# New orders for the step lists of four engines in a hybrid Mamba and attention block

### What does this kernel compute?

```python
x = L0_attn_a_x                                # (16, 512, 128) fp32
x = x + mamba(_layernorm(x))                   # "m" in the lists
x = x + ffn(_layernorm(x))                     # "a": attention and experts, first pass
x = x + linear_attention(_layernorm(x))        # "l"
x = x + ffn(_layernorm(x))                     # "c": the same weights, second pass

# mamba: depthwise convolution, softplus dt, and over t for 256 channels x 16 states
h = exp(dt_t * A) * h + dt_t * B_t * x_t       # 16 scans of length 512 per channel
y_t = sum(h * C_t)                             # then y + Dp*xc, times silu(z), times out_proj_w

# ffn
h = _rmsnorm(x, gamma1)
q = h @ Wq + bq
k, v = split((h @ Wdown + bdown) @ Wup + bup)
att = softmax(q_t . k_t / sqrt(8))             # per token, 16 heads against 16 heads
x = x + (att @ v) @ Wo + bo
h2 = _rmsnorm(x, gamma2)
gate = softmax(h2 @ Wg + bg)                   # 8 experts, all of them computed
return x + einsum('btd,edf,bte->btf', h2, We, gate)

# linear_attention: q, k = elu(.)+1, k normalised per head, (q k^T) v, Wo, residual, layernorm
```

### What does the change do?

The four lists `POOL_PLAN`, `VECTOR_PLAN`, `SCALAR_PLAN` and `TENSOR_PLAN` get new orders. Each list has the same names as before; the functions behind the names are not touched. The diff is cut to the start, to the end of the scans with a0 and a1, and to c0 and c1.

```diff
 POOL_PLAN
-m0.rstd m1.rstd m0.pick m1.taps:0 m1.taps:1 ...
+m0.rstd m0.pick m1.rstd m1.taps:0 m1.taps:1 ...
-m1.w:7 m1.w:8 m1.w:9 m1.w:10 m1.w:11 a0.rstd_ln a0.qk:2 m1.w:12 m1.w:13 m1.w:14 m1.w:15 a0.qk:3 a0.pv:0 a0.pv:2
+m1.w:7 m1.w:8 a0.rstd_ln a0.qk:2 m1.w:9 m1.w:10 a0.qk:3 m1.w:11 m1.w:12 m1.w:13 m1.w:14 m1.w:15 a0.pv:0 a0.pv:2 a1.rstd
 VECTOR_PLAN
-m0.norm m0.taps m1.norm m0.taps1 m0.rows m0.weights m0.xc:0 m0.xc:1 m0.bc m1.xc:0 m0.z:0 m0.z:1 m0.s:0 m0.s:1
-m0.bc_low m1.xc:1 m1.z:0 m0.dt:0 m0.dt:1 m0.u:0 m0.u:1 m0.bx:0 m1.z:1 m0.scan:0 m0.bx:1 m0.scan:1 m0.bx:2 m0.scan:2
+m0.norm m0.taps m1.norm m0.taps1 m0.weights m0.xc:0 m0.xc:1 m0.rows m0.bc m0.bc_low m0.s:0 m0.z:0 m0.z:1 m0.s:1 m1.xc:0
+m0.dt:0 m0.dt:1 m0.u:0 m0.u:1 m0.bx:0 m0.scan:0 m1.z:0 m0.bx:1 m0.scan:1 m1.xc:1 m0.bx:2 m0.scan:2 m1.z:1 m0.scan:3
...
-a0.pv:1 a0.pv:3 a1.norm a0.sum:1 a0.sum:2 a0.total a0.o a0.norm2 a0.logits a0.gate a1.qk:0 a1.score:0 a1.shift:0
-a1.score:1 a1.shift:1 a1.qk:3 a1.pv:0 a1.shift:2 a1.score:3 a1.shift:3 a0.y:0 a0.y:1 a1.total l0.norm a1.pv:3 a1.sum:1
+m1.scan:13 a0.shift:1 m1.scan:14 m1.scan:15 a0.score:2 a0.shift:2 a0.score:3 m1.gate a0.shift:3 a0.pv:1 a0.pv:3 a1.norm
+a0.sum:1 a0.sum:2 a0.total a0.o a1.qk:0 a1.qk:3 a0.norm2 a0.logits a0.gate a1.score:1 a1.score:0 a1.shift:0 a1.shift:1
+a1.score:3 a1.pv:0 a1.shift:2 a1.shift:3 a1.total a0.y:0 a0.y:1 l0.norm a1.pv:3 a1.sum:1 a1.sum:3 a1.o l0.k l0.k_rstd
...
-a1.y:0 a1.y:1 l1.norm l0.out l0.xl c0.norm l1.k l1.k_rstd l1.q l1.v c0.qk:0 c0.qk:1 l1.kv c0.shift:0 c0.score:1
-c0.shift:1 c0.shift:2 c0.pv:2 l1.out l1.xl c0.shift:3 c1.norm c0.pv:3 c0.sum:2 c0.sum:3 c0.total c0.o c1.qk:0 c1.qk:1
+l0.xl c0.norm l1.k l1.k_rstd l1.q l1.v c0.qk:0 c0.qk:1 l1.kv c0.score:1 c0.shift:0 c0.shift:1 l1.out l1.xl c1.norm
+c0.shift:2 c0.shift:3 c0.pv:2 c0.pv:3 c0.sum:2 c0.sum:3 c0.total c0.o c1.qk:0 c1.qk:1 c1.score:1 c0.norm2 c1.shift:0
 SCALAR_PLAN
-m0.nrm m0.nT m0.tap m1.nrm m0.rows_hi m1.nT m0.conv:0 m0.conv:1 m1.tap:0 m1.tap:1 m0.dt_low m0.bc m0.z:0 m0.z:1
-m1.conv:0 m0.abs:0 m0.bc_mid m0.abs:1 m0.exp:0 m1.z:0 m0.exp:1 m1.conv:1 m0.s2:0 m0.s2:1 m0.rates m0.decay:0 m1.z:1
+m0.nrm m0.nT m0.z:0 m0.tap m0.rates m0.rows_hi m1.nrm m0.gains m0.conv:0 m1.nT m0.conv:1 m1.tap:0 m0.bc m0.dt_low
+m0.z:1 m0.bc_mid m0.abs:0 m0.exp:0 m0.abs:1 m1.conv:0 m0.exp:1 m0.s2:0 m0.s2:1 m1.tap:1 m0.bt m1.z:0 m0.decay:0 m0.ut:0
...
-m1.decay:14 m1.bu:15 m1.decay:15 a0.prob:0 a0.prob:1 a0.prob:2 a0.v a0.prob:3 m1.xa a1.scaled a1.nrm a1.hT a0.oT
-a1.lat a0.x1 a0.squares a0.x1T a1.q a1.k a0.gate a1.v a0.gated:0 a0.gated:1 a0.gated:2 a0.gated:3 a0.gated:4 a1.prob:0
+m1.decay:14 m1.decay:15 a0.prob:1 a0.prob:2 a0.prob:3 m1.xa a1.scaled a1.hT a1.lat a1.q a1.k a0.oT a0.x1 a0.squares
+a0.x1T a1.nrm a0.gate a1.v a0.gated:0 a0.gated:1 a0.gated:2 a0.gated:3 a0.gated:4 a0.gated:5 a1.prob:0 a1.prob:1
 TENSOR_PLAN
-m0.turn m0.bias:0 m0.xi m0.conv:0 m1.turn m1.xi:0 m1.xi:1 m0.xp m0.z:0 m0.z:1 m0.dt:0 m0.dt:1 m1.z:0 m1.z:1 m1.xp
+m0.turn m0.bias:0 m0.z:0 m0.xi m0.conv:0 m1.turn m1.xi:0 m0.xp m0.z:1 m0.dt:0 m0.dt:1 m1.xi:1 m0.b:0 m0.bt m1.z:0
...
-m1.but:15 m1.y:12 m1.y:13 m1.y:14 m1.y:15 a0.v m1.out a0.sum:0 a0.sum:3 a1.turn a1.lat a0.o a0.base1 a0.proj a1.q
+m1.y:12 m1.y:13 m1.y:14 m1.y:15 m1.out a0.sum:0 a0.sum:3 a1.turn a1.lat a1.q a1.k a0.o a0.base1 a0.proj a0.x1turn a1.v
```

More of the change, by code:

```diff
@@ L41 @@
 POOL_PLAN = """
-m0.rstd m1.rstd m0.pick m1.taps:0 m1.taps:1 m0.w:0 m0.w:1 m0.w:2 m0.w:3 m0.w:4 m0.w:5 m0.w:6 m0.w:7 m0.w:8 m0.w:9
-m0.w:10 m0.w:11 m0.w:12 m0.w:13 m1.u:1 m0.w:14 m0.w:15 m1.w:0 m1.w:1 m1.y:0 m1.w:2 m1.w:3 m1.w:4 m1.w:5 a0.rstd m1.w:6
-m1.w:7 m1.w:8 m1.w:9 m1.w:10 m1.w:11 a0.rstd_ln a0.qk:2 m1.w:12 m1.w:13 m1.w:14 m1.w:15 a0.qk:3 a0.pv:0 a0.pv:2
-a1.rstd a1.rstd_ln a0.xx1 a0.rstd2 a1.qk:1 a1.qk:2 a0.share:2 a0.share:3 a0.share:4 a1.pv:1 a1.pv:2 l0.xb l0.rstd
-a1.rstd2 a1.xx1 a1.share:0 a1.share:1 a1.share:2 a1.share:3 a1.share:5 a1.share:7 l1.xb l1.rstd l0.out_rstd c0.rstd
@@ L47 @@
-c0.rstd_ln c0.qk:2 c0.qk:3 c0.pv:0 c0.pv:1 l1.out_rstd c1.rstd c1.rstd_ln c1.qk:2 c1.qk:3 c0.rstd2 c1.pv:0 c1.pv:1
-c1.pv:3 c0.xx1 c0.share:3 c0.share:5 c1.rstd2 c0.share:7 c1.xx1 c1.share:0 c1.share:1 c1.share:2 c1.share:3 c1.share:5
+m0.rstd m0.pick m1.rstd m1.taps:0 m1.taps:1 m0.w:0 m0.w:1 m0.w:2 m0.w:3 m0.w:4 m0.w:5 m0.w:6 m0.w:7 m0.w:8 m0.w:9
+m0.w:10 m1.u:1 m0.w:11 m0.w:12 m0.w:13 m0.w:14 m0.w:15 m1.w:0 m1.w:1 m1.y:0 m1.w:2 m1.w:3 m1.w:4 a0.rstd m1.w:5 m1.w:6
+m1.w:7 m1.w:8 a0.rstd_ln a0.qk:2 m1.w:9 m1.w:10 a0.qk:3 m1.w:11 m1.w:12 m1.w:13 m1.w:14 m1.w:15 a0.pv:0 a0.pv:2 a1.rstd
@@ L49 @@
+a1.rstd_ln a1.qk:1 a0.rstd2 a0.xx1 a1.qk:2 a0.share:2 a0.share:3 a0.share:4 a1.pv:1 a1.pv:2 l0.rstd a1.rstd2 l0.xb
+a1.xx1 a1.share:0 a1.share:1 a1.share:2 a1.share:3 a1.share:5 a1.share:7 l1.rstd l0.out_rstd l1.xb c0.rstd c0.rstd_ln
+c0.qk:2 c0.qk:3 l1.out_rstd c0.pv:0 c1.rstd c1.rstd_ln c0.pv:1 c1.qk:2 c1.qk:3 c0.rstd2 c1.pv:0 c1.pv:1 c1.pv:3 c0.xx1
+c0.share:3 c0.share:5 c0.share:7 c1.rstd2 c1.xx1 c1.share:0 c1.share:1 c1.share:2 c1.share:3 c1.share:5
 """
 VECTOR_PLAN = """
-m0.norm m0.taps m1.norm m0.taps1 m0.rows m0.weights m0.xc:0 m0.xc:1 m0.bc m1.xc:0 m0.z:0 m0.z:1 m0.s:0 m0.s:1
@@ L57 @@
-a0.score:0 a0.shift:0 m1.scan:14 m1.scan:15 a0.score:1 a0.shift:1 a0.score:2 a0.shift:2 m1.gate a0.score:3 a0.shift:3
-a0.pv:1 a0.pv:3 a1.norm a0.sum:1 a0.sum:2 a0.total a0.o a0.norm2 a0.logits a0.gate a1.qk:0 a1.score:0 a1.shift:0
-a1.score:1 a1.shift:1 a1.qk:3 a1.pv:0 a1.shift:2 a1.score:3 a1.shift:3 a0.y:0 a0.y:1 a1.total l0.norm a1.pv:3 a1.sum:1
-a1.sum:3 a1.o l0.k l0.q l0.k_rstd a1.norm2 a1.logits a1.gate a1.gated:0 a1.gated:1 a1.gated:2 l0.v l0.kv a1.gated:7
-a1.y:0 a1.y:1 l1.norm l0.out l0.xl c0.norm l1.k l1.k_rstd l1.q l1.v c0.qk:0 c0.qk:1 l1.kv c0.shift:0 c0.score:1
@@ L62 @@
-c0.shift:1 c0.shift:2 c0.pv:2 l1.out l1.xl c0.shift:3 c1.norm c0.pv:3 c0.sum:2 c0.sum:3 c0.total c0.o c1.qk:0 c1.qk:1
-c1.score:1 c1.shift:0 c0.norm2 c1.shift:1 c1.score:3 c0.logits c0.gate c1.shift:2 c1.shift:3 c1.sum:0 c1.total c1.pv:2
-c1.sum:2 c1.sum:3 c1.o c1.norm2 c1.logits c1.gate c1.gated:0 c1.gated:1 c1.gated:3 c0.y:0 c0.y:1 c1.gated:7 c1.y:0
-c1.y:1
+m0.norm m0.taps m1.norm m0.taps1 m0.weights m0.xc:0 m0.xc:1 m0.rows m0.bc m0.bc_low m0.s:0 m0.z:0 m0.z:1 m0.s:1 m1.xc:0
+m0.dt:0 m0.dt:1 m0.u:0 m0.u:1 m0.bx:0 m0.scan:0 m1.z:0 m0.bx:1 m0.scan:1 m1.xc:1 m0.bx:2 m0.scan:2 m1.z:1 m0.scan:3
@@ new lines @@
+m0.scan:4 m1.bc m0.bx:5 m0.scan:5 m1.s:0 m0.scan:6 m0.scan:7 m1.dt:0 m0.bx:8 m1.s:1 m0.scan:8 m0.scan:9 m1.dt:1
+m0.scan:10 m0.bx:11 m0.scan:11 m0.scan:12 m1.u:0 m0.scan:13 m0.bx:14 m0.scan:14 m1.bc_low m0.scan:15 m1.scan:0 m1.bx:1
+m1.scan:1 m0.gate m1.scan:2 m1.scan:3 m0.rows_low m1.bx:4 m1.scan:4 a0.norm m1.scan:5 m1.scan:6 m1.bx:7 m1.scan:7
+m1.scan:8 m1.scan:9 m1.bx:10 m1.scan:10 a0.qk:0 a0.qk:1 a0.score:0 m1.scan:11 m1.scan:12 a0.shift:0 m1.bx:13 a0.score:1
+m1.scan:13 a0.shift:1 m1.scan:14 m1.scan:15 a0.score:2 a0.shift:2 a0.score:3 m1.gate a0.shift:3 a0.pv:1 a0.pv:3 a1.norm
@@ new lines @@
+a0.sum:1 a0.sum:2 a0.total a0.o a1.qk:0 a1.qk:3 a0.norm2 a0.logits a0.gate a1.score:1 a1.score:0 a1.shift:0 a1.shift:1
+a1.score:3 a1.pv:0 a1.shift:2 a1.shift:3 a1.total a0.y:0 a0.y:1 l0.norm a1.pv:3 a1.sum:1 a1.sum:3 a1.o l0.k l0.k_rstd
+a1.norm2 a1.logits a1.gate a1.gated:0 a1.gated:1 a1.gated:2 l0.q l0.v l0.kv a1.gated:7 a1.y:0 a1.y:1 l1.norm l0.out
+l0.xl c0.norm l1.k l1.k_rstd l1.q l1.v c0.qk:0 c0.qk:1 l1.kv c0.score:1 c0.shift:0 c0.shift:1 l1.out l1.xl c1.norm
+c0.shift:2 c0.shift:3 c0.pv:2 c0.pv:3 c0.sum:2 c0.sum:3 c0.total c0.o c1.qk:0 c1.qk:1 c1.score:1 c0.norm2 c1.shift:0
@@ L66 @@
+c1.shift:1 c1.score:3 c0.logits c0.gate c1.shift:2 c1.shift:3 c1.sum:0 c1.total c1.pv:2 c1.sum:2 c1.sum:3 c1.o c1.norm2
+c0.y:0 c0.y:1 c1.logits c1.gate c1.gated:0 c1.gated:1 c1.gated:3 c1.gated:7 c1.y:0 c1.y:1
 """
 SCALAR_PLAN = """
-m0.nrm m0.nT m0.tap m1.nrm m0.rows_hi m1.nT m0.conv:0 m0.conv:1 m1.tap:0 m1.tap:1 m0.dt_low m0.bc m0.z:0 m0.z:1
-m1.conv:0 m0.abs:0 m0.bc_mid m0.abs:1 m0.exp:0 m1.z:0 m0.exp:1 m1.conv:1 m0.s2:0 m0.s2:1 m0.rates m0.decay:0 m1.z:1
-m0.bt m1.dt_low m0.ut:0 m0.ut:1 m0.decay:1 m0.decay:2 m1.bc m0.bu:3 m0.decay:3 m1.abs:0 m0.bu:4 m1.exp:0 m0.decay:4
@@ L71 @@
[L71 to L75, removed]
@@ L76 @@
-m1.decay:14 m1.bu:15 m1.decay:15 a0.prob:0 a0.prob:1 a0.prob:2 a0.v a0.prob:3 m1.xa a1.scaled a1.nrm a1.hT a0.oT
-a1.lat a0.x1 a0.squares a0.x1T a1.q a1.k a0.gate a1.v a0.gated:0 a0.gated:1 a0.gated:2 a0.gated:3 a0.gated:4 a1.prob:0
-a1.prob:1 a0.gated:5 a0.gated:6 a0.gated:7 a1.prob:2 a1.prob:3 l0.nrm l0.nT l0.k_exp l0.q_exp a1.oT l0.k_sq a1.x1
-a1.squares a1.x1T a1.gate a1.gated:3 a1.gated:4 a1.gated:5 a1.gated:6 l0.kvo l1.nrm l1.nT c0.scaled l1.k_exp l1.q_exp
-l1.k_sq c0.hT c0.nrm c0.lat c0.q c0.k c0.v c0.prob:0 c0.prob:1 l1.kvo c0.prob:2 c0.prob:3 c1.scaled c1.nrm c1.hT
@@ L81 @@
-c1.lat c1.q c1.k c0.oT c1.v c0.x1 c0.squares c0.x1T c1.prob:0 c1.prob:1 c0.gate c0.gated:0 c1.prob:2 c1.prob:3
```

(34 more changed lines are left out.)

### What does the profiler show before the change?

One profiled execution on the slowest core, in us unless ns is written; L12 is line 12 of the kernel. 1 busy time (PEld: TensorE's weight loads), 2 busy tenths in 40 slices (PEclk: granted clock), 3 DMA queues, 4 the chain that ended last, 5 costly groups with the idle time before them and its releaser, 6 DMA issues. The chain is left out here.

```text
span 325.2 us, 4164 instructions; the slowest of 8 cores (322.0 to 325.2 us)
## 1 busy us (share of the span) xinstructions
PE 270.9 (83%) x1380; PEld 179.6 (55%) x1380; DVE 261.9 (81%) x397; ACT 190.1 (58%) x450; POOL 213.1 (66%) x127
## 2 busy tenths in 40 slices
PE   8974689889788899977687998778588897999895
PEld 3331244444354444632484896668256796889583
DVE  5535989999999999999994599975639799999551
ACT  2598779989869789761224862454265105526453
POOL 2335046787868898798980899217733963699574
PEclk9996659999999999999997999999959999999999
DMA  6803102343203333400000000000000000000002
GB/s 137 247 1 94 41 12 74 78 97 99 68 33 99 65 99 95 92 8 2 0 0 2 0 1 2 0 0 3 0 0 2 0 0 2 1 2 1 0 3 65
DMA packets 8341, 12.37 MB, mean 38 GB/s; under 512 B 950, under 2 KB 3638, under 8 KB 8192
## 3 DMA queue, kind: packets, MB, share of 16 engines
q1 hardware_dynamic: 8320, 12.11, 14.5%
...
## 5 line engine op out<-in xcount | busy, mean ns | idle before, releaser
L650 POOL TENSOR_TENSOR weighed<-hs,c_sb 128x1024 f32<-128x1024 f32 x32 | 77.8, 2440 | 32.4 <-DVE hs L846 28.9
L1248 PE MATMUL bank<-q_arena,early 128*128 128x128 f32 (+2 forms) x376 | 78.1, 359 | 10.7 <-DVE q_arena L788 5.8
L846 DVE TENSOR_TENSOR_SCAN hs<-d_a,bank 128x1024 f32<-128x1024 f32 x32 | 72.4, 2279 | 2.1 <-POOL weighed L650 1.3
L1248 PE MATMUL bank<-weighed,early 128*128 128x512 f32 x124 | 59.7, 606 | 8.9 <-POOL weighed L650 8.0
L1248 PEld LDWEIGHTS bank<-q_arena,early 128*128 128x128 f32 x376 | 53.5, 193 | 23.3 <-issue 12.5
L1248 PEld LDWEIGHTS bank<-late,q_arena 128*128 128x128 f32 x388 | 47.5, 195 | 8.8 <-issue 3.4
L1248 PE MATMUL bank<-late,q_arena 128*128 128x128 f32 (+1 forms) x388 | 49.3, 278 | 2.7 <-ACT q_arena L1224 1.6
L1125 ACT ACTIVATE d_a<-q_arena,middle 128x511 f32<-128x511 f32 x64 | 42.1, 710 | 8.9 <-DVE hs L846 6.6
L1248 PEld LDWEIGHTS bank<-weighed,early 128*128 128x128 f32 x124 | 21.5, 189 | 35.2 <-POOL weighed L650 17.8
L1237 ACT ACTIVATE q_arena<-bank,q_gate 128x128 f32<-128x128 f32 x96 | 26.2, 390 | 14.2 <-PE bank L1248 12.8
L1143 ACT ACTIVATE b_u<-q_arena 128x256 f32<-128x256 f32 x80 | 33.6, 494 | 1.0 <-PE bank L1373 0.9
...
## 6 DMA issues: line engine op xcount, KB each, us to landing
...
```

What stands on the lines that cost most here:

```text
L650: pool.tensor_tensor(weighed[:, k % 2, :, :], hs[:, k % 2, :, :], c_sb[:, k % C_SLOTS, None, :].broadcast_to([P, HALVES, TOK]), ALU.mult) \
L846: dve.tensor_tensor_scan(hs[:, k % 2, :, :].rearrange("p h t -> p (h t)"), d_a[:, k % 2, :, :].rearrange("p h t -> p (h t)"), input_of(g). ...
L1248: return pe.matmul(out, lhsT, rhs, start=start, stop=stop)
```

### How fast was the old version?

| | before |
|---|---|
| time, median of 3 runs (lowest to highest) | 328.55 us (327.27 to 329.4) |
| span of the profiled execution, slowest core | 325.2 us |
| spans of the 8 cores | 322.0 to 325.2 us |
| TensorE (PE) busy | 270.9 us, 83% |
| VectorE (DVE) busy | 261.9 us, 81% |
| GpSimd (POOL) busy | 213.1 us, 66% |
| ScalarE (ACT) busy | 190.1 us, 58% |

### Faster or slower?

New time over old: 1.0063, so slower.

The changed kernel takes 329.98 us (median of 9 runs, 329.12 to 332.62) beside 328.53 us for the kernel before. The ratio is 1.0063 with a 95% interval of 1.0035 to 1.0091, so the new orders make it a little slower. On the chips of the later experiments some or all cores were granted a lower TensorE clock for a long stretch; so each ratio there is to runs of the kernel before on the same chip, and lengths of stretches are compared among cores at full clock unless it is said otherwise.

What follows compares the result with a forecast made beforehand. VectorE was to set the state-space stage's pace, then dependency chains through four engines the end. Gains of about 3, 2 to 3 and about 2 us sum to 7 to 8; five and a half kept: 323 us, range 317 to 329.

Steps and rivals of the forecast that it cites:

- The sum: The whole kernel: idle time gained at the start, in the first attention pass and at c0's scores, 7 to 8 us together.
- five and a half: The whole kernel: the us of gain kept from 7 to 8, as part would vanish in other waits.
- The start: Ahead of the first scan: second-sequence z and tanh steps moved later gain about 3 us, lasting to the scans' end.
- The wait for ScalarE that the sum was built on: Before the first scan: VectorE waits 2.14 us while ScalarE does the second sequence's z (1.11 waiting, 0.60 work).
- 0.7 us of such work: Before the first scan: VectorE's second z, estimated at 0.7 us, put behind that scan and counted as gain.
- a1's products in a0's wait: First attention pass: two a1 products, 2.28 us each, fill a0's norm2 wait on VectorE, gaining 2 to 3 us.
- the 4.4 us: First attention pass: the shorter of norm2's two waits for ScalarE's squares (10.3 us together), taken to be a0's.
- c0's scores: At c0's peaks, which wait 2.2 us for TensorE: a 2.29 us reduction first and l1's output earlier gain about 2 us.
- The way it could end slower: At a1's products: a late k holds VectorE perhaps twice 2.28 us, delaying a0's gate and experts; 333 us, no chance given.

### Why was the prediction wrong?

The forecast was 323 us, 1.7% faster; the kernel became 0.63% slower (interval 0.35 to 0.91%).

**The main cause.** The main cause of the slower kernel is that VectorE stands still beside GpSimd in one step of the new order, 4.1 us with what follows. The sum took every step's length from the trace before, and let only idle time change. That step of it failed: the lengths changed. The last four operations of l1's final step read two tensors in SBUF. The new order lets GpSimd start a product of 4.07 us on c0's first tile of values at the same moment, and they stand still until it ends: 4.88 us in place of 1.14. c1's normalization and its whole chain follow. With the first input moved to PSUM and no order touched, the four took 1.13 us beside the same product, and the stretch from l1's norm to the end fell from 93.37 to 89.29 us. About 2.6 of these 4.1 us are the stop itself; the other 1.5 came with a fall of TensorE's clock behind it, for on the one core where the stop came without that fall the stretch took 91.91 us. On the cores at full clock of one chip the median span was 324.9 us for the kernel before, 326.8 for the changed one and 322.6 with the input in PSUM: without the stop the new orders gain 2.3 us there. Where some cores had a lower clock, these set the time: the ratio to the kernel before was 1.0015 (0.9993 to 1.0038) with the input in PSUM, and on a like chip 1.0178 for the changed kernel. With two products in a row the four took 8.69 us and the ratio was 1.0269. In the kernel before, where this step meets no product, the same edit gave 0.9983 (0.9961 to 1.0004).

The stop doesn't explain the whole miss. Without it the gain is 2.3 us and not five and a half; most of the rest was lost in the scans, as told below.

The Trainium skill's page "SBUF — State Buffer", section "Who interferes with whom", says that a VectorE instruction with two SBUF inputs contends with a GpSimd instruction that reads SBUF, that the ports they share are an exclusive lock, where issue order decides who blocks, and that one with at most one SBUF input, outside the two-port modes, doesn't contend. These traces agree in all three: 4.88 us beside a product of 4.07; GpSimd's weighing of the states at 3.25 us where VectorE began first, beside 2.36 in the median; and 1.13 us with one input in PSUM.

**The start: about 3 us, which should reach the end of the scans.** The first scan did begin 2.75 us earlier (medians of the cores). But VectorE's idle time ahead of it fell by 1.4 us only, from 16.1 to 14.7. The wait for ScalarE that the sum was built on was mis-sized: VectorE stood 2.14 us in it on the profiled core and 1.5 in the median, and the two steps of that kind still wait 1.3 us between them. The other 1.3 us are VectorE's own work, three steps of the second sequence of 0.66 to 0.67 us each put behind the scan's start, less what steps ahead of it grew. On an engine that is full that isn't a gain. The forecast counted 0.7 us of such work as one and reasoned that VectorE's fullness would carry the lead; fullness is what cancels it. By a0's output the lead had become a lag of 1.65 us. From the first scan to a0's output VectorE was busy 129.9 us in place of 125.3, with no more idle time than before. About 2.0 us of this is the moved work; the rest is steps with two SBUF inputs that grew: the one that makes the low parts of the weight rows (`m0.rows_low`) from 1.08 to 2.84 us, one dt step from 2.12 to 4.16. How much of this could be won back stays open. With the low rows made in 1.08 us where GpSimd was idle, another step met GpSimd on four of six cores and the stretch stayed at 133.80 us, beside 133.34; on the two where none did it took 132.06 and 132.07.

**a1's products in a0's wait: 2 to 3 us.** The gain came: from a0's output to l1's norm it took 54.82 us instead of 57.53, 2.71 us less. But the wait was the wrong one. a0's norm2 was the longer of the two, as the kernel before shows on the profiled core, and the 4.4 us were c1's, which are still there:

```profile
180.41 0.16 DVE L977 TENSOR_REDUCE q_var<-q_g_sum 128x4 f32<-128x8 f32 x1 [5.88 <-ACT q_arena L1219]
```

In the changed kernel the two products and the wait ahead of them stand in its place, 6.0 us:

```profile
177.78 4.49 DVE L528 TENSOR_TENSOR q_arena<-bank,q_arena 128x2048 f32<-128x2048 f32 x2 [1.54 <-ACT q_arena L1199]
```

So the mechanism held, but that the gain fell within 2 to 3 us is partly luck.

**c0's scores: about 2 us.** The aim was met: VectorE came to l1's output 6.4 us earlier (255.1 for 261.5 us, medians of the cores). This earliness, with l1's rstd now ahead of c0's products in GpSimd's list, brought l1's final step onto GpSimd's product. With the stop removed the stretch from l1's norm to the end was 0.6 us shorter than before, not 2: up to c0's output it gained 1.7 us, and 1.1 us of that were lost behind it.

**The way it could end slower.** The forecast named a late k of a1, with VectorE standing in front of a1's products for some 4.6 us. VectorE waited 1.5 us there and the stretch still gained. The kernel did end slower, but not in this way: the forecast named no step that would grow.
